# Four-layer graph network on Trainium2: a layernorm's passes ahead of the last LSTM input products, two PSUM copies on another engine, and another order for the last half

## The chip, the cores and the metric

The kernel runs on all 8 cores of one Trainium2 chip. Each core takes 8 of the 64 batches and no core talks to another. The time is device microseconds of the slowest core. Below, PE is TensorE, DVE is VectorE, ACT is ScalarE, POOL is GpSimd and SP is SyncE, and all five run their own instruction lists and meet only at semaphores.

## The reference

`x` is 64 x 128 x 128. Four sublayers follow each other, each as layernorm(x + sublayer(x)) without learned scale:

```
x = _layernorm(x + _L0_gnn_ref(x, ...))   # attention over 256 edges, segment softmax
x = _layernorm(x + _L1_gnn_ref(x, ...))   # two graph convolutions, then 4 LSTM sweeps over windows of 1..4 nodes
x = _layernorm(x + _L2_gnn_ref(x, ...))   # two graph convolutions, (x + relu(h)) * 0.5
x = _layernorm(x + _L3_gnn_ref(x, ...))   # causal-masked attention with adj as bias, then @ Wo
```

What the change touches is the last step of layer L1 (the LSTM's sweep over windows of 4 nodes, and the layernorm behind it) and the whole of the last layernorm:

```
q, k, v = split(x @ Wqkv); scores = q k^T / sqrt(128) + adj; attn = softmax(where(causal, scores, -1e30))
y = attn @ v @ Wo;  x = (r - mean(r)) / sqrt(var(r) + 1e-5)   with r = x + y
```

## The kernel before

A core's 8 batches are two groups g of 4; in the later layers each group is two halves h of 2 batches, so the unit of work is a 128 x 256 tile. Everything stays on the chip between the first loads and the output tile `o_s`. The order of the work is written out by hand, engine by engine: each engine's block is a list of calls, and each call begins with a wait on a semaphore.

**The LSTM.** `STEPS` are the 10 cell updates (sweep p = 1..4, step s < p), and `UNITS` is the order of the 20 pairs (step, group). The last three are (9, 0), (8, 1), (9, 1): the last step of group 0, then the last but one and the last of group 1. For a unit PE does the products with the last hidden state (`hidden_part`, four matmuls), then already the products of the next step with its input (`input_part`, four matmuls, which need no new state). ACT applies tanh to the gates (L908) and to the cell (L917), and DVE does the rest (L1154, L1157, L1159 and L1169, which writes `hid` or the final `h_quads`).

**Second layernorm, group 0.** Behind unit (8, 1) PE adds the residual: `residual(0)` (L641, four passes for two matmuls; all float32 matmuls show two weight loads and two matmuls here) and `with_h(0)` (L648), which waits for the `h_quads` of unit (9, 0). DVE takes the statistics of the sum (L1116, L1119, L1200) between its work for unit (8, 1) and that for unit (9, 1).

**Attention.** PE does, for each half: queries (L726), scores (L732), values (L738), mask (L714), the turn of the probabilities (L746) and the product with the values (L752). DVE takes the row maxima (L1256) and copies the values out of PSUM (`keep_attention_values`, L1261, four copies). ACT copies the queries (L942), does the exponentials (L949) and copies the turned probabilities (`keep_pT`, L954).

**Last layernorm.** For each half DVE does `result` (L1273, two tiles), `result_stats` (L1204, two tiles) and `collect` (L1210, two tiles); ACT makes the inverse root from it (`half_root`: L884, L887). Group 0 is scaled on POOL (`first_results`, L420, four tiles). Of group 1, tiles 0 and 1 are scaled by ACT (`shifted_results`, L959), for which DVE first makes the shift (`minus_mean`, L1128), and tiles 2 and 3 by DVE (L1123). SP sends group 0 when POOL is done (L320) and group 1 when both ACT and DVE are (L323), and waits for both landings; that ends the kernel.

## Time and profile before

| | before |
|---|---|
| median of 3 runs | 114.56 us (114.2 to 115.09) |
| the profiled execution's own time | 114.39 us |
| its span on the slowest core (core 6) | 112.7 us (cores: 111.6 to 112.7) |
| PE busy, weight loads busy | 101.5 us (90%), 84.4 us (75%) |
| DVE, ACT, POOL busy | 69.3, 68.2, 23.7 us |
| chain that ended last | PE 57%, DVE 20%, ACT 11%, DMA 5%, issue 2% |
| HBM read and written | 4.28 MB, 0.52 MB |
| granted TensorE clock, mean | 0.980 to 0.994 |

The span is the time from a core's first to its last instruction; the device time has 1.7 us around it. The chain that ended last is followed back from the last instruction: at each step to what released it, or to the instruction before it on its engine. An engine's busy share alone doesn't tell whether it is waited for.

### The profile page before, as it was taken

The page shows a single profiled execution, that of the slowest core. Times are in us where ns is not written, and L with a number is a line of the kernel's source. Part 1 is how long each engine was busy: PE and PEld are TensorE (multiplying, and loading weights), DVE is VectorE, ACT ScalarE, POOL GpSimd, SP SyncE. Part 2 cuts the span into 40 slices and gives each one's busy share as a digit, 9 for nine tenths or more (in the row PEclk, how much of TensorE's full clock was granted, in tenths as well). Part 3 has the DMA queues.
Part 4 walks back from the last instruction along what each step waited for, and adds up shares of the span by engine and source line. Part 5 has one row for each costly group of instructions (what it writes and reads, how often), then busy time and mean ns, then how long its engine had stood idle before and what let it go on. Part 6 is the DMA issues. An engine that isn't in the chain of part 4 may idle for free.

```text
span 112.7 us, 1894 instructions; the slowest of 8 cores (111.6 to 112.7 us)
## 1 busy us (share of the span) xinstructions
PE 101.5 (90%) x662; PEld 84.4 (75%) x662; DVE 69.3 (61%) x244; ACT 68.2 (61%) x189; POOL 23.7 (21%) x52
## 2 busy tenths in 40 slices
PE   6998998999899999899989998999979999999700
PEld 2377876598599346689979997999968999989600
DVE  0672984999920225446375748566785667978970
ACT  3017988022656889468676876877567263486751
POOL 6747500100000006600000000000065305050460
PEclk9999999999999999999999999999999999999996
DMA  2999991000000000000000000000000000000004
GB/s 66 151 300 309 311 344 45 0 3 0 0 0 6 0 3 3 0 0 0 0 0 6 0 0 0 0 0 6 0 0 0 3 0 0 6 0 3 0 0 186
DMA packets 2314, 4.93 MB, mean 44 GB/s; under 512 B 512, under 2 KB 896, under 8 KB 2304
## 3 DMA queue, kind: packets, MB, share of 16 engines
q1 hardware_dynamic: 2016, 4.74, 14.2%
q8 instruction: 5, 0.08, 0.3%
q10 hardware_dynamic: 288, 0.07, 0.3%
q14 instruction: 5, 0.04, 0.1%
HBM read 4.28 MB, written 0.52 MB: 43 GB/s over the span
## 4 chain that ended last, share of the span: by engine, by line
PE 57%; DVE 20%; ACT 11%; DMA 5%; issue 2%; SPq 1%; ACTq 0%; DVEq 0%
PE ps L623 22%; PE ps L442 5%; DMA we<-early 5%; ACT gate_t L908 4%; DVE wv L1077 2%; PE ps L501 2%; DVE stats L1116 2%; ACT tanh_c L917 2%; PE ps L648 2%; PE ps L613 2%; PE ps L691 2%; PE ps L704 2%; PE ps L732 2%; PE ps L681 2%; PE ps L699 2%
## 5 line engine op out<-in xcount | busy, mean ns | idle before, releaser
L908 ACT ACTIVATE gate_t<-ps,gate_bias 128x128 f32<-128x128 f32 (+3 forms) x72 | 25.3, 421 | 4.6 <-PE ps L623 4.0
L623 PE MATMUL ps<-hid,lw 128*128 128x128 f32 (+2 forms) x96 | 15.2, 307 | 0.5 <-DVE hid L1169 0.4
L623 PEld LDWEIGHTS ps<-hid,lw 128*128 128x128 f32 x96 | 13.4, 191 | 1.5 <-DVE hid L1169 1.1
L623 PE MATMUL ps<-h_all,lw 128*128 128x256 f32 (+1 forms) x40 | 11.9, 450 | 0.0
L623 PEld LDWEIGHTS ps<-h_all,lw 128*128 128x128 f32 x40 | 7.5, 188 | 4.5 <-issue 3.3
L917 ACT ACTIVATE tanh_c<-gate_t 128x128 f32<-128x128 f32 (+2 forms) x18 | 6.2, 344 | 7.2 <-DVE gate_t L1159 6.3
L623 PE MATMUL ps<-h_quads,lw 128*128 128x128 f32 x60 | 7.9, 278 | 0.5 <-DVE h_quads L1169 0.5
L404 POOL TENSOR_TENSOR rstd<-var_eps,mhalf 128x4 f32<-128x4 f32 x1 | 1.0, 1040 | 34.1 <-DVE var_eps L1200 34.1
L884 ACT ACTIVATE log_var<-moments,ln_eps 128x2 f32<-128x2 f32 (+1 forms) x12 | 3.5, 293 | 7.6 <-DVE moments L1210 5.0
L623 PEld LDWEIGHTS ps<-h_quads,lw 128*128 128x128 f32 x60 | 7.2, 192 | 0.9 <-DVE h_quads L1169 0.9
L623 PE MATMUL ps<-h_thirds,lw 128*128 128x168 f32 x44 | 7.2, 311 | 0.4 <-DVE h_thirds L1169 0.4
L1154 DVE SCALAR_TENSOR_TENSOR input_gated<-gate_t 128x128 f32<-128x128 f32 (+2 forms) x12 | 3.9, 327 | 5.6 <-ACT gate_t L908 5.6
L623 PEld LDWEIGHTS ps<-h_thirds,lw 128*128 128x128 f32 x44 | 6.7, 188 | 0.7 <-issue 0.6
L454 PE MATMUL ps<-warm 128*128 128x512 bf16 x18 | 6.0, 500 | 1.1 <-DVE warm L1006 1.1
L1169 DVE SCALAR_TENSOR_TENSOR hid<-gate_t,tanh_c 128x128 f32<-128x128 f32 (+2 forms) x12 | 3.9, 328 | 4.9 <-ACT tanh_c L917 4.9
L393 POOL COPY h_thirds<-h_all 128x168 f32<-128x168 f32 x2 | 1.2, 614 | 23.6 <-DVE h_all L1169 23.6
L1151 DVE SCALAR_TENSOR_TENSOR gate_t<-gate_t 128x512 f32<-128x512 f32 (+3 forms) x8 | 3.7, 456 | 3.4 <-ACT gate_t L908 3.3
L454 PEld LDWEIGHTS ps<-warm 128*128 128x128 bf16 x18 | 2.1, 123 | 4.1 <-issue 2.4
L1123 DVE TENSOR_SCALAR x<-ps,moments,rstd 128x128 f32<-128x128 f32 x12 | 4.2, 402 | 1.6 <-ACT rstd L887 1.6
L414 POOL TENSOR_SCALAR x<-u_s,moments,rstd 128x128 f32<-128x128 f32 x4 | 3.1, 792 | 8.5 <-ACT rstd L887 8.5
L1143 DVE TENSOR_SCALAR h_all<-ps 128x512 f32<-128x512 f32 x1 | 0.7, 692 | 6.1 <-PE ps L613 6.1
L877 ACT ACTIVATE y_s<-ps 128x512 f32<-128x512 f32 x2 | 1.2, 598 | 5.3 <-PE ps L586 5.3
(212 smaller groups left out, 240.8 us busy)
## 6 DMA issues: line engine op xcount, KB each, us to landing
lw<-lstm_w SPq DMA_DIRECT2D x3, 512.0 KB, 11.0
wl<-late SPq DMA_DIRECT2D x1, 704.0 KB, 10.2
xT<-xt SPq DMA_DIRECT2D x2, 256.0 KB, 5.2
x<-xn SPq DMA_DIRECT2D x1, 512.0 KB, 7.5
out<-o_s SPq DMA_DIRECT2D x2, 256.0 KB, 2.3
we<-early SPq DMA_DIRECT2D x1, 256.0 KB, 6.1
lw<-lstm_w SPq DMA_DIRECT2D x1, 256.0 KB, 7.8
rb<-row_bias SPq DMA_DIRECT2D x1, 192.0 KB, 6.0
```

What stands on the lines that cost most here:

```text
L414: nc.gpsimd.tensor_scalar(tile(x3[:, g, :], b), tile(u_s[:, g, :], b), moments[:, 2, g, b, 0:1], rstd[:, 2, g, b:b + 1], ALU.subtract, ALU ...
L442: m = mm(tile(dst, b), tile(src_s, b), w, start=start, stop=True, skip_group_check=not start)
L454: mm(at, warm[:], per_group_row(warm[:]), start=True, stop=True)
L501: m = mm(bank(g, 2 + half)[:, b * E:(b + 1) * E], part[:, g * GRP + 2 * half + b, :], endsT, start=part is q_hi and b == 0, stop=part is q ...
L623: m = mm(gate_at(k, g, q), lw[:, mat, q, :], h, start=opens and opens_bank(k, q), stop=True, skip_group_check=True)
L884: activation(log_var[:, j, g, of], moments[:, j, g, of, 1], ACT.Ln, bias=ln_eps[:, 0:1] if j == 2 else ln_eps[:, 1:2]).then_inc(S["root_ok ...
L908: m = activation(gate_out(k, g, q), gate_at(k, g, q), ACT.Tanh, scale=0.5 if p == 1 else 0.25, bias=gate_bias[:, p - 1, q:q + 1])
L917: activation(tanh_of(k, g), cell_of(k, g), ACT.Tanh, scale=0.5).then_inc(S["l_tanh"], 1)
L1123: return v.tensor_scalar(tile(dst, b), src(b), moments[:, j, g, b, 0:1], rstd[:, j, g, b:b + 1], ALU.subtract, ALU.mult)
L1151: v.scalar_tensor_tensor(out=cell, in0=i, scalar=1.0, in1=gg, op0=ALU.add, op1=ALU.mult).then_inc(S["l_cell"], 1)
L1154: v.scalar_tensor_tensor(out=input_gated[:, g, 0:w], in0=i, scalar=1.0, in1=gg, op0=ALU.add, op1=ALU.mult)
L1169: return v.scalar_tensor_tensor(out=out, in0=one, scalar=1.0, in1=other, op0=ALU.add, op1=ALU.mult)
```

## The change

Four edits, all of them to lists of calls:

1. PE, at unit (8, 1): `residual(0)` and `with_h(0)` stand ahead of `input_part(9, 1)` and no longer behind it.
2. The values of group 0 are copied by ACT (`first_values`, a new semaphore `v3f_ok`); DVE keeps the two copies of group 1 (`second_values`).
3. The last layernorm: on DVE `result_stats(1, 0)`, `collect(3, 0, 1)` and `collect(3, 1, 0)` stand ahead of `inverse_sums(1, 1)` and `result(1, 1)`, and `minus_mean` stands ahead of `collect(3, 1, 1)`. On ACT `keep_pT(1, 1)` stands ahead of `half_root(3, 0, 0)`, and `shifted_results` ahead of `half_root(3, 1, 1)`.
4. SP sends group 1 as two transfers of two batches, the first when ACT's two tiles are ready and the second when DVE's are.

```diff
--- before.py
+++ after.py
@@ -192,12 +192,12 @@
                  "z_mm z_ok l_ok v_mm vhi_ok v_ok logit_mm diff_ok exp_ok ext_mm ext_ok total_mm vd_mm wv_ok y_mm y_ok r1_mm "
                  "x1_ok ax1_mm ax1_ok ax1v_ok h2v_ok maskhi_ok masklo_ok h1_mm h1_ok ah1_mm ah1_ok h2_mm h2_ok rs_mm rs_ok rsrows_ok w3_mm w3_ok "
                  "bias_ok half_ok lws_ok even3_ok even4_ok l_gate l_ig l_f l_cell l_tanh l_h r2_mm x2_ok turned_mm turned_ok "
-                 "h1T_mm h1T_ok n2_mm n2_ok conv_mm x3v_ok x3p_ok x3T_mm x3T_ok q3_mm q3_ok v3_mm v3_ok sc_mm max_ok p_ok "
+                 "h1T_mm h1T_ok n2_mm n2_ok conv_mm x3v_ok x3p_ok x3T_mm x3T_ok q3_mm q3_ok v3_mm v3_ok v3f_ok sc_mm max_ok p_ok "
                  "pT_mm pT_ok zz_mm mv_ok root_ok shift_ok out_ok outp_ok outs_ok").split()
         S = {n: sem(n) for n in names}
         s_xt = [sem(f"s_xt{g}") for g in range(G)]
         s_lw = [sem(f"s_lw{k}") for k in range(SKIPS)]
-        d_out = [sem(f"d_out{g}") for g in range(G)]
+        d_out = [sem(f"d_out{k}") for k in range(G + 1)]
 
         def bank(g, k):
             return ps[:, 4 * g + k, :]
@@ -318,11 +318,12 @@
                     sp.dma_start(wl[:], late).then_inc(S["s_late"], 16)
             sp.wait_ge(S["outp_ok"], GRP)
             sp.dma_start(out[:, 0:GRP, :], by_batch(o_s[:, 0, :])).then_inc(d_out[0], 16)
-            sp.wait_ge(S["outs_ok"], GRP // 2)
-            sp.wait_ge(S["out_ok"], GRP // 2)
-            sp.dma_start(out[:, GRP:2 * GRP, :], by_batch(o_s[:, 1, :])).then_inc(d_out[1], 16)
-            for g in range(G):
-                sp.wait_ge(d_out[g], 16)
+            for h, ready in enumerate(("outs_ok", "out_ok")):
+                sp.wait_ge(S[ready], GRP // 2)
+                sp.dma_start(out[:, GRP + 2 * h:GRP + 2 * h + 2, :],
+                             one_half(o_s[:, 1, :], h).rearrange("p (b n) -> p b n", b=2)).then_inc(d_out[1 + h], 16)
+            for landed in d_out:
+                sp.wait_ge(landed, 16)
 
 
         @block.gpsimd
@@ -660,11 +661,11 @@
                     hidden_part(k, g)
                 else:
                     input_part(k, g, before)
-                if not is_final(k):
-                    input_part(k + 1, g, before)
                 if (k, g) == UNITS[-2]:
                     residual(0)
                     with_h(0)
+                if not is_final(k):
+                    input_part(k + 1, g, before)
             residual(1)
 
 
@@ -740,7 +741,7 @@
                 m.then_inc(S["v3_mm"], 1)
 
             def turn_probabilities(g, h):
-                pe.wait_ge(S["v3_ok"], half_number(g, h))
+                pe.wait_ge(S[("v3f_ok", "v3_ok")[g]], h + 1)
                 for b in range(2):
                     pe.wait_ge(S["p_ok"], 2 * half_number(g, h) + b - 1)
                     m = nc.tensor.transpose(tile(work_bank(g, h), 2 + b), tile(p3[:, g, :], 2 * h + b), ident[:])
@@ -949,6 +950,10 @@
                     activation(tile(p3[:, g, :], b), tile(turn_bank(g, h), 2 + b % 2), ACT.Exp, bias=nmax[:, r:r + 1],
                                accum_out=rowsum[:, r:r + 1]).then_inc(S["p_ok"], 1)
 
+            def first_values(h):
+                act.wait_ge(S["v3_mm"], half_number(0, h))
+                copy(one_half(v3[:, 0, :], h), work_bank(0, h)[:, 0:HALF]).then_inc(S["v3f_ok"], 1)
+
             def keep_pT(g, h):
                 act.wait_ge(S["pT_mm"], half_number(g, h))
                 copy(one_half(pT[:, g, :], h), work_bank(g, h)[:, HALF:BANK]).then_inc(S["pT_ok"], 1)
@@ -976,20 +981,22 @@
             keep_queries(0, 1)
             half_root(2, 1, 1)
             exponentials(0, 0)
+            first_values(0)
             keep_queries(1, 0)
             exponentials(0, 1)
             keep_pT(0, 0)
+            first_values(1)
             keep_queries(1, 1)
             exponentials(1, 0)
             keep_pT(0, 1)
             keep_pT(1, 0)
             exponentials(1, 1)
+            keep_pT(1, 1)
             half_root(3, 0, 0)
-            keep_pT(1, 1)
             half_root(3, 0, 1)
             half_root(3, 1, 0)
+            shifted_results()
             half_root(3, 1, 1)
-            shifted_results()
 
 
         @block.vector
@@ -1256,9 +1263,9 @@
                 v.tensor_reduce(nmax[:, r:r + 2], turn_bank(g, h)[:, HALF:BANK].rearrange("p (b n) -> p b n", b=2),
                                 AX_X, ALU.max, negate=True).then_inc(S["max_ok"], 1)
 
-            def keep_attention_values(g, h):
-                dve.wait_ge(S["v3_mm"], half_number(g, h))
-                v.tensor_copy(one_half(v3[:, g, :], h), work_bank(g, h)[:, 0:HALF]).then_inc(S["v3_ok"], 1)
+            def second_values(h):
+                dve.wait_ge(S["v3_mm"], half_number(1, h))
+                v.tensor_copy(one_half(v3[:, 1, :], h), work_bank(1, h)[:, 0:HALF]).then_inc(S["v3_ok"], 1)
 
             def inverse_sums(g, h):
                 dve.wait_ge(S["p_ok"], 2 * half_number(g, h))
@@ -1305,32 +1312,30 @@
             collect(2, 1, 1, s11)
             row_maxima(0, 0)
             keep_x3T(1, 0)
-            keep_attention_values(0, 0)
-            keep_attention_values(0, 1)
             row_maxima(0, 1)
             keep_x3T(1, 1)
             i00 = inverse_sums(0, 0)
             i01 = inverse_sums(0, 1)
             row_maxima(1, 0)
-            keep_attention_values(1, 0)
+            second_values(0)
             r00 = result(0, 0, i00)
             s00 = result_stats(0, 0, r00)
             row_maxima(1, 1)
             collect(3, 0, 0, s00)
-            keep_attention_values(1, 1)
+            second_values(1)
             i10 = inverse_sums(1, 0)
             r01 = result(0, 1, i01)
             r10 = result(1, 0, i10)
             s01 = result_stats(0, 1, r01)
+            s10 = result_stats(1, 0, r10)
+            collect(3, 0, 1, s01)
+            collect(3, 1, 0, s10)
             i11 = inverse_sums(1, 1)
-            collect(3, 0, 1, s01)
             r11 = result(1, 1, i11)
-            s10 = result_stats(1, 0, r10)
             s11 = result_stats(1, 1, r11)
-            collect(3, 1, 0, s10)
-            collect(3, 1, 1, s11)
             dve.wait_ge(S["rstd_ok"], 8 + half_number(1, 0))
             minus_mean(3, 1, shift[:, 1, 0:2], slice(0, 2)).then_inc(S["shift_ok"], 1)
+            collect(3, 1, 1, s11)
             dve.wait_ge(S["rstd_ok"], 8 + half_number(1, 1))
             for b in range(2, GRP):
                 normalise_tile(3, 1, b, tiles(r4[:, 1, :]), o_s[:, 1, :]).then_inc(S["out_ok"], 1)
```

PE at the end of the LSTM, in program order; `hid` rows are hidden parts, `h_quads,lw` rows input parts, `ident` rows the residual and `half_ident` rows `with_h`. Before:

```order
L623 MATMUL ps<-hid,lw 128x128 x4
L623 MATMUL ps<-h_quads,lw 128x128 x4
L623 MATMUL ps<-hid,lw 128x128 x8
L623 MATMUL ps<-h_quads,lw 128x128 x4
L641 MATMUL ps<-x,ident 128x256 x2
L648 MATMUL ps<-half_ident,h_quads 128x128 x4
L623 MATMUL ps<-hid,lw 128x128 x4
```

And the same place now:

```order
L624 MATMUL ps<-hid,lw 128x128 x4
L624 MATMUL ps<-h_quads,lw 128x128 x4
L624 MATMUL ps<-hid,lw 128x128 x8
L642 MATMUL ps<-x,ident 128x256 x2
L649 MATMUL ps<-half_ident,h_quads 128x128 x4
L624 MATMUL ps<-h_quads,lw 128x128 x4
L624 MATMUL ps<-hid,lw 128x128 x4
```

The last four input products moved from ahead of the residual to directly ahead of the last hidden part.

DVE in the last layernorm, from `inverse_sums(1, 0)` on; `r` rows are `result`, `rinv` rows `inverse_sums`. Before:

```order
L1266 RECIPROCAL rinv<-rowsum 128x2
L1273 SCALAR_TENSOR_TENSOR r<-ps,rinv,x_56 128x128 x4
L1204 BN_STATS stats<-r 128x6 x2
L1266 RECIPROCAL rinv<-rowsum 128x2
L1210 BN_AGGR moments<-stats 128x2 x2
L1273 SCALAR_TENSOR_TENSOR r<-ps,rinv,x_56 128x128 x2
L1204 BN_STATS stats<-r 128x6 x4
L1210 BN_AGGR moments<-stats 128x2 x4
L1128 SCALAR_TENSOR_TENSOR shift<-moments,rstd 128x2
L1123 TENSOR_SCALAR o_s<-r,moments,rstd 128x128 x2
```

Now:

```order
L1273 RECIPROCAL rinv<-rowsum 128x2
L1280 SCALAR_TENSOR_TENSOR r<-ps,rinv,x_56 128x128 x4
L1211 BN_STATS stats<-r 128x6 x4
L1217 BN_AGGR moments<-stats 128x2 x4
L1273 RECIPROCAL rinv<-rowsum 128x2
L1280 SCALAR_TENSOR_TENSOR r<-ps,rinv,x_56 128x128 x2
L1211 BN_STATS stats<-r 128x6 x2
L1135 SCALAR_TENSOR_TENSOR shift<-moments,rstd 128x2
L1217 BN_AGGR moments<-stats 128x2 x2
L1130 TENSOR_SCALAR o_s<-r,moments,rstd 128x128 x2
```

Two more statistics and two more aggregations now stand ahead of the last result (the `r` row with x2), and the shift stands ahead of the last two aggregations.

SP's list at its end, as the difference between the two:

```order
 L316 DMA lw<-lstm_w 128x1024 x2
 L320 DMA out<-o_s 128x512
-L323 DMA out<-o_s 128x512
+L323 DMA out<-o_s 128x256 x2
 L63 UNCONDITIONAL_BRANCH
```

Three transfers instead of two go through SP, the first of them still that of group 0.

## Rows read from the trace of the kernel before

**Rows 1.** Chain that ended last, in time order (start us, us, what), core 6

```profile
79.96 0.90 DVE stats L1116 x4
...
82.94 1.16 PE ps L648 x8
...
107.51 0.78 DVE stats L1204 x4
```

**Rows 2.** Timeline 76 to 83 us: start, us, engine, line, operation [idle before <-releaser]

```profile
77.00 0.97 PEld L623 LDWEIGHTS ps<-h_quads,lw 128*128 128x128 f32 x8
...
77.43 1.12 ACT L908 ACTIVATE gate_t<-ps,gate_bias 128x128 f32<-128x128 f32 x4
77.55 0.29 DVE L1169 SCALAR_TENSOR_TENSOR h_quads<-gate_t,tanh_c 128x128 f32<-128x128 f32 x1 [0.38 <-ACT tanh_c L917]
77.89 0.73 PEld L641 LDWEIGHTS ps<-x,ident 128*128 128x128 f32 x4
...
78.07 0.29 DVE L1154 SCALAR_TENSOR_TENSOR input_gated<-gate_t 128x128 f32<-128x128 f32 x1 [0.22 <-ACT gate_t L908]
...
78.65 1.08 PEld L648 LDWEIGHTS ps<-half_ident,h_quads 128*128 128x128 f32 x8
...
79.32 0.29 DVE L1169 SCALAR_TENSOR_TENSOR hid<-gate_t,tanh_c 128x128 f32<-128x128 f32 x1 [0.38 <-ACT tanh_c L917]
79.66 0.97 PEld L623 LDWEIGHTS ps<-hid,lw 128*128 128x128 f32 x8
...
79.96 0.89 DVE L1116 BATCH_NORM_STATS2 stats<-ps 128x6 f32<-128x128 f32 x4 [0.35 <-PE ps L648]
80.41 1.14 ACT L908 ACTIVATE gate_t<-ps,gate_bias 128x128 f32<-128x128 f32 x4 [1.13 <-PE ps L623]
...
81.38 0.28 DVE L1154 SCALAR_TENSOR_TENSOR input_gated<-gate_t 128x128 f32<-128x128 f32 x1
```

**Rows 3.** Timeline 99 to 103 us, the values' copies and what waits

```profile
99.33 0.98 DVE L1261 COPY v<-ps 128x256 f32<-128x256 f32 x2
...
99.90 0.36 PEld L746 LDWEIGHTS ps<-ident,p 128*128 128x128 f32 x2
...
100.32 0.38 ACT L942 ACTIVATE q<-ps 128x256 f32<-128x256 f32 x1 [0.47 <-PE ps L726]
...
100.87 0.14 PEld L721 LDWEIGHTS ps<-ident,x 128*128 128x128 f32 x1 [0.26 <-POOL x L414]
```

**Rows 4.** Timeline 105 to 111 us, the last layernorm and SP's issues

```profile
105.73 0.37 ACT L954 COPY pT<-ps 128x256 f32<-128x256 f32 x1
105.82 3.24 POOL L420 TENSOR_SCALAR o_s<-r,moments,rstd 128x128 f32<-128x128 f32 x4 [5.01 <-ACT rstd L887]
...
106.47 0.15 DVE L1266 RECIPROCAL rinv<-rowsum 128x2 f32<-128x2 f32 x1
106.58 0.25 DVE L1210 BATCH_NORM_AGGREGATE moments<-stats 128x2 f32<-128x6 f32 x2
...
106.90 0.61 DVE L1273 SCALAR_TENSOR_TENSOR r<-ps,rinv,x 128x128 f32<-128x128 f32 x2
...
108.91 0.28 ACT L884 ACTIVATE log_var<-moments,ln_eps 128x2 f32<-128x2 f32 x1
...
109.09 0.35 SPq L320 DMA_DIRECT2D out<-o_s  x1
...
109.33 0.86 ACT L959 ACTIVATE o_s<-r,shift,rstd 128x128 f32<-128x128 f32 x2
109.46 0.60 DVE L1123 TENSOR_SCALAR o_s<-r,moments,rstd 128x128 f32<-128x128 f32 x2 [0.26 <-ACT rstd L887]
...
110.22 0.34 SPq L323 DMA_DIRECT2D out<-o_s  x1
```

**Rows 5.** Stretches behind the first output issue: last columns PEclk, DMA share, GB/s

```profile
109.93:110.73 0.80, 0.00 (x0) 0.00 (x0) 0.14 (x1) 0.27 (x1) 0.00 (x0) 0.94 0.85 328
...
111.06:111.81 0.75, 0.00 (x0) 0.00 (x0) 0.00 (x0) 0.00 (x0) 0.00 (x0) 0.50 0.91 350
```

## The prediction

> **What bounds the kernel now.** I read the chain that ended last first, then the timelines of its three stretches that the change touches, and the windows behind the last issue. The chain runs over PE for 57% of the span. At the LSTM's end it leaves PE at 79.96 us for DVE's four statistics of the second layernorm, 0.90 us [rows 1]; from 82.94 on it is PE alone for some 21 us; at 107.51 it is DVE's statistics of the last layernorm [rows 1], and from a little ahead of them to the end only that layernorm's short operations, its transfer and the end. So a shortening counts in full where DVE holds up the last LSTM unit and in the last 6 us, and counts for nothing on DVE or ACT in between, unless PE waits for it.
>
> In the first stretch the reader is to see two things. DVE is free of unit (8, 1) at 79.32 + 0.29 = 79.61 but begins the statistics at 79.96, since `with_h(0)` on PE is only then done: 0.35 us idle. And ACT begins the gates of unit (9, 1) at 80.41, while DVE begins that unit at 81.38, 0.97 us later; in the unit ahead the same step follows 77.43 at 78.07, 0.64 us later [rows 2]. DVE is 0.33 us late there, by the statistics.
>
> **Edit 1, the layernorm's passes ahead.** Nothing is added. In the new order PE's residual takes the place of the input products at 77.00, and its four weight loads and the next wait take 78.65 - 77.89 = 0.76, so `with_h(0)` could load at 77.76. It needs the `h_quads` that DVE writes until 77.55 + 0.29 = 77.84 [rows 2], with a handover of about 0.04: it loads at 77.88, a hole of 0.12 us on PE. Its statistics began 79.96 - 78.65 = 1.31 behind its first load; the loads after a hole follow 0.1 faster, so 1.2 to 1.3 behind 77.88 is 79.1 to 79.2, before DVE is free. The statistics then begin right behind the `hid` row, at about 79.52 (operations of DVE follow each other some 0.2 after a start), 0.44 earlier than 79.96, and DVE is ready for unit (9, 1) at 80.94. Now ACT binds: 80.41 + 0.64 = 81.05 to 81.07, against 81.38. That is 0.31 us at the first operation and 0.25 to 0.28 at the last of the unit, since the third gate comes by ACT's own pace. The moved input products cost nothing by themselves: `with_h(0)` from 77.88 takes 0.89, the eight input loads 77.89 - 77.00 = 0.89, so the last hidden part can load at 79.66, which is where it stands [rows 2] and where its own `hid` arrives. The cover is exact to a few hundredths; a hole larger by x costs x less of the gain. Bounds: 0.15 (the hole reaches ACT) to 0.35 (all of DVE's idle). I take **0.28 us gained**, and since PE is the chain from there to 104 us, and the work of the other engines moves with it, it is kept.
>
> **Edit 2, the values.** DVE loses two copies, 0.98 us; ACT gains two. ACT's row for a copy of that size is 0.37 [rows 4]. The first goes behind the exponentials (0, 0), which end 0.47 ahead of the queries at 100.32, at 99.85; ACT overlaps operations by about 0.1, so the copy runs from 99.74 to 100.11, ahead of the queries. PE's turn of the probabilities loaded at 99.90 and now waits for this copy until about 100.15: 0.25 late at the first load, some 0.14 at the second, which had waited for the probabilities anyway. What comes next on PE is the mask and the turn of group 1's second half, whose second tile waits for POOL until 100.87 with 0.26 idle [rows 3]. The 0.14 is inside that hole, so it costs nothing; without POOL's wait it would cost 0.14. DVE's row maxima (0, 1) move 0.8 earlier, but their exponentials are queued behind the queries at 100.32 on ACT, so nothing comes of it. The second copy lies in ACT's idle time before the next queries. I take **0**, bounds -0.1 to +0.15.
>
> **Edit 3, ACT's order.** `keep_pT(1, 1)` ran at 105.73 [rows 4] and the turn that releases it ended about then, so moving it up gives 0 to 0.05. The root of half (0, 0) goes behind it: the copy's 0.35, the logarithm's 0.32 and the exponential's 0.20 end at 106.60, and POOL, which started 0.10 behind that root, starts at 106.70 where it started at 105.82. With its 3.24 us it ends at 109.94, and SP's first issue goes from 109.09 to 109.96.
>
> **Edit 3, DVE's order.** DVE got to the reciprocal of half (1, 1) at 106.47 and to its result at 106.90, as PE was done [rows 4]. Now two statistics stand first (half of the 0.78 for four [rows 1], 0.39), then two pairs of aggregations (0.25 for one pair [rows 4], overlapped some 0.3 for both), then the reciprocal 0.15 and its handover 0.04: 107.35, against 106.90, **0.45 later**, bounds 0.3 and 0.65. The result takes 0.61 with 0.03 handover, two statistics 0.39: the shift stands at 108.39 to 108.55. ACT scales tiles 0 and 1 from 108.59; its second starts 0.38 after, and 0.38 later, at 109.35, the last root begins. Before, DVE's last two tiles began 109.46 - 108.91 = 0.55 behind that root's start and took 0.60 [rows 4]: now 109.90 to 110.50, against 110.06. Tiles 0 and 1 are ready at 109.45 instead of 110.19. So of group 1 one half is 0.7 earlier, the other 0.45 later.
>
> **Edit 4, SP.** The order is group 0, first half, second half. Group 0 is issued at 109.96, each issue takes 0.35 and about 0.04 to the next: 110.35 and 110.74. Both halves are ready by then (109.45, 110.50), so **POOL's lateness and the issues set the end**, not DVE. The last issue stood at 110.22, 0.52 earlier. Before, data flowed 0.84 behind an issue (109.09 to 109.93), 256 KB in 0.80 and 0.75 at 328 and 350 GB/s, until 111.81 [rows 5]. Now group 0 flows from 110.80 to 111.57; the halves, 0.37 to 0.40 each, are issued early enough to follow without a gap, and the last data is there at 112.3 to 112.4: 0.5 to 0.6 later. I take **0.52 us lost**. Two things bound it: 0.17, if the last half needs no room behind the others (110.74 + 0.84 + 0.40 = 111.98 against 111.81), and 0.6.
>
> The Trainium skill, DMA: Bandwidth & Descriptors, "Anatomy of one DMA", gives a DMA a fixed cost of about 2.0 us and bytes at 436 GB/s, each for itself. As an estimate from that page, 256 KB would take 2.60 from the issue and 128 KB 2.30, so the end would move by 0.52 - 0.30 = 0.22, and the kernel would come out at 114.5. No row shows a DMA of 128 KB to HBM, and the span ends 112.7 - 110.22 = 2.5 behind the issue of 256 KB, all the program's closing included.
>
> **The sum.** -0.28 + 0 + 0.52 = +0.24 us: the profiled execution's 114.39 becomes 114.6 and its span 112.7 becomes 112.9. The median of before is 0.17 above the profiled time, so the median becomes 114.56 + 0.24 = **114.8 us**.
>
> **The rivals.**
> - *The halves don't queue.* The last half lands as if alone: +0.17 - 0.28 = -0.11, 114.45 us. For it: the ready half leaves early and each is half as long. Against it: 256 KB keep the DMA engines busy for 85 to 91% of their window [rows 5], so three transfers issued 0.39 apart must stand in line.
> - *The front gains nothing.* PE's hole makes the last hidden part late by as much as DVE wins: 0 + 0.52, 115.1 us. Against it: 0.12 us of hole meets 0.33 of lateness.
> - *ACT's copies hold PE up.* If the turn is later than POOL's hole, 0.15 is added for each of the two copies: 115.1 us.
> - *Slower by over 1%.* The halves move 1 KB per partition instead of 2 KB. If that were bound by the piece and not by the bytes, each half would still take 0.78: 0.78 more, 115.6 us. It passes +1% (115.7) where a half takes 0.85 or more. Against it: the 328 and 350 GB/s don't look like a limit by pieces, but no row shows the smaller ones.
> - *Faster by over 1%.* This would want 1.2 us; the whole idle time of DVE and PE at the two places is 0.35 + 0.26. Nothing shows it.
>
> **How the numbers follow.** Forecast (114.6 to 115.0) 0.55, halves that don't queue 0.17, front or copies worse (about 115.1) 0.16, halves slow (115.4 to 115.8) 0.08, something faster 0.04. The runs of before spread from 114.2 to 115.09, which a median of a few runs carries too. The range takes in the first three cases and the lower part of the fourth: 114.2 to 115.4. About 1% is what a measurement of this kernel can tell from no change; by these cases faster 0.04, the same 0.89, slower 0.07.
>
> **What would show it.** Right: no idle time before the second layernorm's statistics, and the last unit's first DVE operation 0.64 to 0.66 behind the gates' start; PE's wait for POOL at about the same length or shorter; the last result 0.45 later than the last product's end; POOL's last tile behind 109.6 (109.94 less 0.28), ahead of ACT's and DVE's last; three issues about 0.39 apart; data of the three without a gap. Wrong: a hole before the last hidden part of over 0.1; PE waiting for ACT's value copies longer than POOL's wait; a half taking 0.6 us or more; or the last issue coming before 110.3.

## The result and the profile after

| | before | changed |
|---|---|---|
| median | 114.56 us (22 runs, 3 of them shown above) | 114.81 us (22 runs) |
| ratio, 95% interval | | 1.0027 (1.0014 to 1.0040) |
| span of the profiled execution, slowest core | 112.7 us | 113.4 us (cores: 112.1 to 113.4) |
| DVE, ACT busy | 69.3, 68.2 us | 68.7, 68.7 us |
| chain that ended last | PE 57%, DVE 20%, DMA 5% | PE 55%, DVE 22%, DMA 6% |

The change makes the kernel 0.3 us slower, clear of noise and well under 1%. The forecast was +0.24 us; the medians differ by 0.25 and the ratio makes it 0.31. The slowest core of the profiled execution is now core 7, and cores differ by up to a microsecond before the LSTM starts, so times are compared below from a mark that all versions have: the start of the DVE row that writes the last `h_quads`, at 82.59 us in the trace of the kernel before, core 6, and at 82.82 in that of the changed kernel, core 7. "Behind the mark" is the time since then, as the median of the eight cores; from core to core these differ by 0.02 us or less up to the issues.

The timeline at the end of the LSTM in the changed kernel, core 7, answers to [rows 2]:

```profile
77.47 0.73 PEld L642 LDWEIGHTS ps<-x,ident 128*128 128x128 f32 x4
...
78.37 0.97 PEld L649 LDWEIGHTS ps<-half_ident,h_quads 128*128 128x128 f32 x8 [0.17 <-DVE h_quads L1176]
...
79.26 0.97 PEld L624 LDWEIGHTS ps<-h_quads,lw 128*128 128x128 f32 x8
...
79.80 0.29 DVE L1176 SCALAR_TENSOR_TENSOR hid<-gate_t,tanh_c 128x128 f32<-128x128 f32 x1 [0.38 <-ACT tanh_c L918]
80.00 0.89 DVE L1123 BATCH_NORM_STATS2 stats<-ps 128x6 f32<-128x128 f32 x4
80.15 0.97 PEld L624 LDWEIGHTS ps<-hid,lw 128*128 128x128 f32 x8
...
80.91 1.14 ACT L909 ACTIVATE gate_t<-ps,gate_bias 128x128 f32<-128x128 f32 x4 [1.15 <-PE ps L624]
...
81.57 0.29 DVE L1161 SCALAR_TENSOR_TENSOR input_gated<-gate_t 128x128 f32<-128x128 f32 x1
...
82.82 0.29 DVE L1176 SCALAR_TENSOR_TENSOR h_quads<-gate_t,tanh_c 128x128 f32<-128x128 f32 x1 [0.38 <-ACT tanh_c L918]
```

DVE's 0.35 us of idle time ahead of the statistics are gone; they start 0.20 behind the start of `hid`. The first operation of the last unit stands 81.57 - 80.91 = 0.66 behind the gates, where it stood 0.97 behind. PE does wait for `h_quads`, for 0.17 us where 0.12 was forecast, but the last hidden part still loads 0.06 behind the end of its `hid` (80.15 against 79.80 + 0.29), as before. From the end of `hid` to the mark it is 2.73 us instead of 2.98.

The timeline of the last layernorm, same core, answers to [rows 4]:

```profile
105.95 0.37 ACT L959 COPY pT<-ps 128x256 f32<-128x256 f32 x1 [0.42 <-PE ps L747]
106.22 0.30 ACT L885 ACTIVATE log_var<-moments,ln_eps 128x2 f32<-128x2 f32 x1
106.29 0.86 DVE L1211 BATCH_NORM_STATS2 stats<-r 128x6 f32<-128x128 f32 x4
...
106.85 3.12 POOL L421 TENSOR_SCALAR o_s<-r,moments,rstd 128x128 f32<-128x128 f32 x4 [5.81 <-ACT rstd L888]
107.07 0.37 DVE L1217 BATCH_NORM_AGGREGATE moments<-stats 128x2 f32<-128x6 f32 x4
...
107.59 0.61 DVE L1280 SCALAR_TENSOR_TENSOR r<-ps,rinv,x 128x128 f32<-128x128 f32 x2
...
109.99 0.35 SPq L320 DMA_DIRECT2D out<-o_s  x1
110.22 0.60 DVE L1130 TENSOR_SCALAR o_s<-r,moments,rstd 128x128 f32<-128x128 f32 x2 [1.21 <-ACT rstd L888]
110.38 0.92 SPq L323 DMA_DIRECT2D out<-o_s  x2
```

Behind the mark, the last result starts at 107.59 - 82.82 = 24.77 us, where it started at 106.90 - 82.59 = 24.31; POOL starts at 24.03 instead of 23.23; the first issue stands at 27.17 instead of 26.49. The windows behind that issue (the last two columns are the DMA share and GB/s), same core, answer to [rows 5]:

```profile
110.78:112.52 1.74, 0.00 (x0) 0.00 (x0) 0.05 (x1) 0.00 (x0) 0.00 (x0) 0.50 0.83 301
112.52:113.42 0.90, 0.00 (x0) 0.00 (x0) 0.00 (x0) 0.00 (x0) 0.00 (x0) 0.50 0.00 0
```

301 GB/s for 1.74 us are the 512 KB of the whole output: the three transfers flow without the gap of 0.33 us that stood between the two of before.

### The profile page after: what moved, and what is told of

It is laid out like the page before. It is cut to its first block, busy times and chain, and to the rows that moved or that the text cites. A ratio compares the mean times of both kernels' runs of the same rounds, so it can differ in the third digit from the quotient of the medians.

```text
span 113.4 us, 1894 instructions; the slowest of 8 cores (112.1 to 113.4 us)
## 1 busy us (share of the span) xinstructions
PE 101.4 (89%) x662; PEld 84.2 (74%) x662; DVE 68.7 (61%) x242; ACT 68.7 (61%) x191; POOL 23.8 (21%) x52
## 4 chain that ended last, share of the span: by engine, by line
PE 55%; DVE 22%; ACT 11%; DMA 6%; issue 2%; SPq 1%; DVEq 0%; ACTq 0%
PE ps L624 21%; DMA we<-early 6%; ACT gate_t L909 6%; PE ps L443 5%; DVE wv L1084 2%; PE ps L502 2%; DVE r L1280 2%; ACT tanh_c L918 2%; PE ps L649 2%; PE ps L614 2%; PE ps L692 2%; PE ps L682 2%; PE ps L705 2%; PE ps L700 2%; DVE stats L1211 2%
```

## The experiments

The theory after the result: the front gives 0.25, ACT's copies cost nothing, and the loss of the tail is not DVE's lateness alone but that group 0's transfer starts late and those of group 1 queue behind it. The rival: each edit of the tail costs its own lateness, and POOL's is hidden. Each version was compared with the kernel before on the same chip. The versions were run on several chips, so two versions are compared by their ratios. In the summary, issue and data times are behind the mark, and the last column runs from the mark to the end of the span, each in one profiled execution:

| version | ratio (95% interval) | first issue | last issue | last data | end |
|---|---|---|---|---|---|
| before | 1 | 26.49 | 27.63 | 29.31 | 30.14 |
| changed | 1.0027 (1.0014, 1.0040) | 27.17 | 28.04 | 29.65 | 30.72 |
| edit 1 alone | 0.9978 (0.9965, 0.9991) | 26.49 | 27.63 | 29.31 | 30.27 |
| edit 2 alone | 0.9998 (0.9988, 1.0008) | 26.49 | 27.62 | 29.31 | 30.20 |
| edit 3 alone | 1.0041 (1.0028, 1.0054) | 27.18 | 28.10 | 29.79 | 30.72 |
| edit 4 alone | 1.0017 (1.0009, 1.0026) | 26.49 | 28.01 | 29.49 | 30.46 |
| changed, root (0, 0) back | 0.9997 (0.9986, 1.0008) | 26.74 | 27.96 | 29.34 | 30.32 |
| changed, order of before | 1.0007 (0.9993, 1.0020) | 26.49 | 28.00 | 29.49 | 30.43 |
| own order, first try | 1.0043 (1.0025, 1.0062) | 27.39 | 27.85 | 29.77 | 30.78 |
| edit 2, first copy doubled | 1.0016 (0.9999, 1.0033) | 26.62 | 27.76 | 29.44 | 30.27 |
| own order, second try | 0.9968 (0.9945, 0.9990) | 26.80 | 27.26 | 29.19 | 30.13 |
| root's move alone | 1.0031 (1.0007, 1.0055) | 27.17 | 27.75 | 29.57 | 30.56 |
| DVE's order alone | 1.0019 (0.9995, 1.0044) | 26.74 | 28.02 | 29.71 | 30.62 |
| own order, third try | 0.9956 (0.9939, 0.9974) | 26.49 | 27.28 | 28.98 | 29.94 |

**The four edits, one at a time.** The hunks are those of the diff ahead of the prediction. Edit 1 alone:

```diff
-                if not is_final(k):
-                    input_part(k + 1, g, before)
                 if (k, g) == UNITS[-2]:
                     residual(0)
                     with_h(0)
+                if not is_final(k):
+                    input_part(k + 1, g, before)
```

> Before with edit 1 alone (residual and with_h of group 0 ahead of the last input products). My theory: DVE's statistics start right behind its hid operation and the end moves by -0.25 us (-0.2 to -0.3), about 114.3 where before is 114.56; from hid of unit (8, 1) (end) to the final h_quads (start) 2.73 us instead of 2.99. Rival (PE's hole eats it): 0, and the last hidden part loads 0.1 or more behind its hid.

Measured: ratio 0.9978, -0.25 us; 2.73 us from `hid` to the mark. The tail behind the mark is that of before to the last issue and the last data. So the gain is made in front of the mark and kept.

Edit 2 alone, with the wait, the copies and the calls that belong to it:

```diff
-                pe.wait_ge(S["v3_ok"], half_number(g, h))
+                pe.wait_ge(S[("v3f_ok", "v3_ok")[g]], h + 1)
...
             exponentials(0, 0)
+            first_values(0)
...
             keep_pT(0, 0)
+            first_values(1)
...
-            keep_attention_values(0, 0)
-            keep_attention_values(0, 1)
```

> Before with edit 2 alone (values of group 0 copied by ScalarE). My theory: 0.0 us (within 0.1): the turn of the probabilities loads some 0.14 later, and PE's wait for POOL before the second turn of group 1 shrinks by as much. Rival (PE is held up): +0.15 to +0.3 us, with POOL's wait unchanged. Rival (row maxima earlier help): -0.1 to -0.3 us, the last product with the values ending earlier against the final h_quads.

Measured: 0.9998. What PE's weight loads waited for between 97 and 106 us in this version (core 2; us in total, times, longest):

```profile
PEld ps L752 <- ACT pT L958: 0.7, 1, 0.7
PEld ps L746 <- ACT v L954: 0.3, 1, 0.3
PEld ps L721 <- POOL x L414: 0.2, 1, 0.2
```

The first row is the last product's wait for its pT, which the kernel before has too (0.65 us). PE waits 0.28 for the values' copy, and its wait for POOL falls from 0.26 to 0.16. The last pT stands at 23.13 behind the mark, where it stood at 23.14.

Edit 3 alone is the hunk of DVE from `s01` on, as in the changed kernel. ACT's part:

```diff
+            keep_pT(1, 1)
             half_root(3, 0, 0)
-            keep_pT(1, 1)
             half_root(3, 0, 1)
             half_root(3, 1, 0)
+            shifted_results()
             half_root(3, 1, 1)
-            shifted_results()
```

> Before with edit 3 alone (DVE's and ScalarE's order in the last layernorm), one transfer for group 1 as before. My theory: the result of half (1, 1) begins 0.46 us later, DVE's last tiles end 0.53 later, POOL's last tile 0.68 later; the single transfer of group 1 goes 0.53 later and has the DMA engines to itself, so +0.5 us (0.4 to 0.6). Rival (POOL's lateness counts by itself): +0.7 us or more. Rival (the order is neutral and the split costs): +0.1 or less.

Measured: 1.0041, +0.47 us. The single transfer of group 1 goes at 28.10, 0.47 later, and its last data are 0.48 later. The first issue is 0.69 later.

Edit 4 alone, SP's hunk:

```diff
-            sp.dma_start(out[:, GRP:2 * GRP, :], by_batch(o_s[:, 1, :])).then_inc(d_out[1], 16)
+            for h, ready in enumerate(("outs_ok", "out_ok")):
+                sp.wait_ge(S[ready], GRP // 2)
+                sp.dma_start(out[:, GRP + 2 * h:GRP + 2 * h + 2, :],
...
```

> Before with edit 4 alone (group 1 as two transfers of 128 KB). My theory: the first half goes at the old time, the second 0.47 us later (an issue of 128 KB takes 0.43); as it is half as long, its data end only 0.1 to 0.2 us later, so +0.15 us (0.05 to 0.3). Rival (each DMA has its fixed time and the size counts for 0.3 per 128 KB): +0.47 - 0.30 = +0.17, the same to measurement, but the landing is then 0.3 shorter than the 2.02 us of a 256 KB one. Rival (the split is the whole loss of the change): +0.5 us.

Measured: 1.0017, +0.20 us. SP's timeline of this version, core 3:

```profile
108.66 0.35 SPq L320 DMA_DIRECT2D out<-o_s  x1
109.79 0.82 SPq L323 DMA_DIRECT2D out<-o_s  x2
```

The second half can only go when the first is issued, 0.39 us later, although DVE's tiles were ready at 27.47, ahead of ACT's at 27.60. The ratios of the single edits sum to -0.22 - 0.02 + 0.41 + 0.17 = +0.34%, and the changed kernel has +0.27%: the intervals don't tell the two apart. The last data do: edits 3 and 4 alone have them 0.48 and 0.18 later, both in the changed kernel only 0.34. There ACT's tiles are ready at 26.94, so the first half goes right behind group 0; against edit 3 alone the last data come 0.14 earlier, at the same end (30.72).

**What of the tail costs.** One call is moved back in the changed kernel:

```diff
             exponentials(1, 1)
+            half_root(3, 0, 0)
             keep_pT(1, 1)
-            half_root(3, 0, 0)
             half_root(3, 0, 1)
```

> The changed kernel with ScalarE's half_root(3, 0, 0) back ahead of keep_pT(1, 1), so that POOL starts group 0 at the old time. If the lateness of POOL and the queue of three transfers set the changed kernel's end: the first issue 0.4 us earlier, the last issue unchanged (DVE's tiles are ready at 28.00 us behind the final h_quads, against the issue at 28.04), the data of the last half no longer behind others, so -0.35 us against the changed kernel (about 114.3 where before is 114.3). Rival (DVE's late tiles set it alone): within 0.1 of the changed kernel, 114.6.

Measured: 0.9997, 0.34 us under the changed kernel by the two ratios (0.30% of 114.3), whose intervals don't touch. DVE's order is as late as before this move (the last result again at 24.77), and the last issue is 0.08 earlier. The first issue is 0.43 earlier, and the last data with it 0.31. The rival, that DVE's tiles set the end alone, is out. POOL's rows of this version, core 1, show why the first issue is not back at 26.49 but at 26.74:

```profile
105.16 1.57 POOL L421 TENSOR_SCALAR o_s<-r,moments,rstd 128x128 f32<-128x128 f32 x2 [5.00 <-ACT rstd L888]
107.08 1.57 POOL L421 TENSOR_SCALAR o_s<-r,moments,rstd 128x128 f32<-128x128 f32 x2 [0.36 <-ACT rstd L888]
```

POOL starts at the old time, but its second pair waits 0.36 us for the root of half (0, 1), whose `collect` DVE's order has moved behind two more statistics.

In "changed, order of before" all of edit 3 is taken back and edits 1, 2 and 4 stay; against the changed kernel:

```diff
-            keep_pT(1, 1)
             half_root(3, 0, 0)
+            keep_pT(1, 1)
...
             s01 = result_stats(0, 1, r01)
-            s10 = result_stats(1, 0, r10)
-            collect(3, 0, 1, s01)
-            collect(3, 1, 0, s10)
             i11 = inverse_sums(1, 1)
+            collect(3, 0, 1, s01)
             r11 = result(1, 1, i11)
+            s10 = result_stats(1, 0, r10)
...
```

> The changed kernel with DVE's and ScalarE's order of the last layernorm as before (edits 1, 2 and 4). If the parts measured alone add up: -0.25 + 0 + 0.20 = -0.05 us against before. Rival (they don't: the split is free only when the halves are ready apart, as in the changed kernel): the same number, but then the split's cost in the changed kernel must be 0, which this run and the one of edit 3 alone give by difference.

Measured: 1.0007, +0.08 us against -0.05 expected; the interval takes both in. The last data, 29.49, are those of edit 4 alone. The version with root (0, 0) back has DVE's order and the same three transfers, and its last data are at 29.34: with the split in place DVE's order costs nothing, and what edit 3 costs in the changed kernel is the root's move.

The same move made in the kernel before, and nothing else:

```diff
-            half_root(3, 0, 0)
             keep_pT(1, 1)
+            half_root(3, 0, 0)
```

> Before with one call moved: ScalarE's half_root(3, 0, 0) behind keep_pT(1, 1), nothing else. Theory (POOL's lateness counts through the queue of transfers): POOL starts 0.8 later, its last tile 0.68 later (27.15 behind the final h_quads), the first issue with it, the last issue unchanged or nearly (27.63), and its data wait for those of group 0: +0.2 us (0.1 to 0.3). Rival (a late POOL is hidden, since group 1 is still later): 0. Rival (it gains, as the copy comes sooner): -0.05 or better.

Measured: 1.0031, +0.35 us with a wide interval (0.08 to 0.63 us), which takes in the 0.2 expected; the last data are 0.26 later. Of these, 0.12 are the last issue's own: DVE's shift (L1128), for which ACT's tiles wait, takes 0.37 us in this version where it took 0.16, on all cores, and why is open. The other 0.14 are not explained by the last issue. So POOL's lateness is not hidden, although group 1 is issued after it. POOL's and SP's rows of this version, core 3:

```profile
106.48 3.12 POOL L420 TENSOR_SCALAR o_s<-r,moments,rstd 128x128 f32<-128x128 f32 x4 [5.81 <-ACT rstd L887]
...
109.63 0.35 SPq L320 DMA_DIRECT2D out<-o_s  x1
...
110.20 0.34 SPq L323 DMA_DIRECT2D out<-o_s  x1
```

and the window of its data: 512 KB without a gap.

```profile
110.43:112.03 1.60, 0.00 (x0) 0.00 (x0) 0.00 (x0) 0.00 (x0) 0.00 (x0) 0.50 0.86 326
```

The counterpart is DVE's part of edit 3 in the kernel before, with ACT's root (0, 0) left where it was:

```diff
             s01 = result_stats(0, 1, r01)
+            s10 = result_stats(1, 0, r10)
+            collect(3, 0, 1, s01)
+            collect(3, 1, 0, s10)
             i11 = inverse_sums(1, 1)
-            collect(3, 0, 1, s01)
             r11 = result(1, 1, i11)
-            s10 = result_stats(1, 0, r10)
```

> Edit 3 without that call's move: DVE's order and ScalarE's shifted_results ahead of the last root. Theory: the last result 0.46 later, DVE's tiles end at 27.93 behind the final h_quads, the issue of group 1 0.4 later (28.03), its data alone: +0.4 us (0.3 to 0.5), so that nearly all of edit 3's cost with one transfer is DVE's. Rival (it is the root's move): +0.1 or less.

Measured: 1.0019, with a wide interval that takes 1 in; the last data are 0.40 later, at 29.71. By the last data either part of edit 3 alone costs, 0.26 and 0.40, and both together 0.48, little more than the larger one and not the sum: their ways to the end run side by side.

**The buffer on PE.** Edit 2 with one more copy of the same PSUM half, into a tile that nothing reads, ahead of the first:

```diff
                 act.wait_ge(S["v3_mm"], half_number(0, h))
+                if h == 0:
+                    copy(ax1[:, 0, 0:HALF], work_bank(0, h)[:, 0:HALF])
```

> Edit 2 alone with the first copy of the values preceded by one more of the same size into an unused tile, 0.28 us longer on ScalarE. If POOL's wait is a buffer of 0.26 us, of which edit 2 uses 0.14: PE's turn is 0.42 late instead of 0.14 and passes the buffer by about 0.15, so the last pT is 23.27 to 23.30 us behind the final h_quads instead of 23.13, and the kernel +0.15 us. Rival (there is no buffer, the chain goes over other engines): 23.13 as before. Rival (all counts): +0.4.

Measured: the last pT stands at 23.26 behind the mark instead of 23.13, and the last result, POOL's start, both issues and the last data move by 0.12 to 0.13 with it; the ratio, 1.0016, agrees but doesn't decide. PE's waits between 97 and 106 us (core 5):

```profile
PEld ps L752 <- ACT pT L960: 0.7, 1, 0.7
PEld ps L746 <- ACT v L956: 0.6, 1, 0.6
```

POOL's wait is gone from the list: it was the buffer. Twice the copy costs 0.13 us in the trace where one costs nothing.

**A better order.** If the last result's statistics are what counts, DVE should do the statistics of (1, 0) in the time in which it waits for PE, and the last result at once behind them. First try, with edit 1:

```diff
+            i11 = inverse_sums(1, 1)
             s01 = result_stats(0, 1, r01)
-            i11 = inverse_sums(1, 1)
-            collect(3, 0, 1, s01)
-            r11 = result(1, 1, i11)
             s10 = result_stats(1, 0, r10)
+            r11 = result(1, 1, i11)
+            collect(3, 0, 1, s01)
+            collect(3, 1, 0, s10)
             s11 = result_stats(1, 1, r11)
-            collect(3, 1, 0, s10)
             collect(3, 1, 1, s11)
```

> Edit 1, and an order of my own for DVE's last layernorm: inverse_sums(1, 1) ahead of result_stats(0, 1), then result_stats(1, 0), then result(1, 1) at once, and only then the aggregations of (0, 1) and (1, 0); ScalarE as before, one transfer for group 1, values on DVE. My theory (what counts is how soon the last result and its statistics come, and statistics fit into DVE's wait for PE): the last result at most 0.1 later than before, the last aggregation 0.35 to 0.45 earlier, the last issue as much, and 0.25 + 0.3 to 0.4 in all: -0.6 us (-0.45 to -0.7), about 113.75 where before is 114.3. Rival (the first transfer is in the way of the second): only -0.4.

Measured: 1.0043, slower by 0.49 us where I expected 0.6 faster. DVE did what was planned: the last result at 24.32, its tiles ready at 27.12 instead of 27.47. But POOL's and SP's rows, core 0, show what I had left out:

```profile
105.13 1.57 POOL L420 TENSOR_SCALAR o_s<-r,moments,rstd 128x128 f32<-128x128 f32 x2 [5.01 <-ACT rstd L887]
107.63 1.62 POOL L420 TENSOR_SCALAR o_s<-r,moments,rstd 128x128 f32<-128x128 f32 x2 [0.93 <-ACT rstd L887]
...
109.28 0.35 SPq L320 DMA_DIRECT2D out<-o_s  x1
109.75 0.36 SPq L323 DMA_DIRECT2D out<-o_s  x1
```

`collect(3, 0, 1)` had slipped behind the last result, POOL waits 0.93 us for its second pair, and SP, which issues group 0 first, holds group 1 back until 27.85.

In the second try `collect(3, 0, 1)` stands ahead of the last result, behind both statistics; against the first try:

```diff
             s10 = result_stats(1, 0, r10)
-            r11 = result(1, 1, i11)
             collect(3, 0, 1, s01)
+            r11 = result(1, 1, i11)
             collect(3, 1, 0, s10)
```

> Like the order of my own before it, but with collect(3, 0, 1) ahead of the last result, so that POOL's second pair isn't late: edit 1, inverse_sums(1, 1) ahead of result_stats(0, 1), then result_stats(1, 0), collect(3, 0, 1), result(1, 1), collect(3, 1, 0), and the rest as before. Theory (group 0's way over POOL must come first on SP, and only then does an earlier DVE count): first issue 26.49 us behind the final h_quads as before, the last result 0.15 to 0.2 later than before, the last issue 0.25 to 0.35 earlier than before (27.3 instead of 27.63), the whole -0.5 us against before (-0.4 to -0.6), 0.3 better than edit 1 alone. Rival (the transfer of group 1 waits behind that of group 0): -0.25 to -0.35, no better than edit 1 alone.

Measured: 0.9968. The last issue is 0.37 earlier than in the kernel before and the last data only 0.12: POOL still waits 0.41 for its second pair, the first issue is at 26.80, and the data flow without a gap behind it. The rival was right about the data. By the ratio this try gains 0.37 us, between the two expectations, and its interval overlaps that of edit 1 alone.

In the third try DVE's list is that of before as far as `collect(3, 0, 1)`; edit 1 stays. Against the kernel before:

```diff
             collect(3, 0, 1, s01)
-            r11 = result(1, 1, i11)
             s10 = result_stats(1, 0, r10)
-            s11 = result_stats(1, 1, r11)
+            r11 = result(1, 1, i11)
             collect(3, 1, 0, s10)
+            s11 = result_stats(1, 1, r11)
             collect(3, 1, 1, s11)
```

> Edit 1, and DVE's last layernorm as before up to collect(3, 0, 1), so that POOL and the first transfer are not late at all; only behind it result_stats(1, 0) moves ahead of result(1, 1), and collect(3, 1, 0) behind that result. Theory (both ways to the end count: group 0's transfer must start as before, and the last tiles must come earlier): first issue 26.49 us behind the final h_quads, the last result 0.25 later than before, the last tiles and the last issue 0.2 to 0.25 earlier (27.4), the last data 0.2 to 0.3 earlier (29.0 to 29.1 against 29.31), the whole -0.25 - 0.25 = -0.5 us against before, ratio 0.9957, and 0.25 under edit 1 alone. Rival (the landing behind the last data takes back what the data win): no more than edit 1 alone, ratio 0.998.

Measured: 0.9956 (0.9939 to 0.9974), 0.5 us faster than the kernel before and 0.8 faster than the changed one. Against edit 1 alone the last data are 0.33 earlier, at 28.98, but the intervals of the two ratios overlap, so that this gain is shown by the trace and not by the time. The timeline of the last layernorm, core 2 (the mark is at 82.23):

```profile
105.46 3.24 POOL L420 TENSOR_SCALAR o_s<-r,moments,rstd 128x128 f32<-128x128 f32 x4 [5.00 <-ACT rstd L887]
...
106.22 0.25 DVE L1210 BATCH_NORM_AGGREGATE moments<-stats 128x2 f32<-128x6 f32 x2
106.39 0.45 DVE L1204 BATCH_NORM_STATS2 stats<-r 128x6 f32<-128x128 f32 x2
...
106.76 0.59 DVE L1273 SCALAR_TENSOR_TENSOR r<-ps,rinv,x 128x128 f32<-128x128 f32 x2
...
107.27 0.24 DVE L1210 BATCH_NORM_AGGREGATE moments<-stats 128x2 f32<-128x6 f32 x2
107.42 0.46 DVE L1204 BATCH_NORM_STATS2 stats<-r 128x6 f32<-128x128 f32 x2
...
108.73 0.35 SPq L320 DMA_DIRECT2D out<-o_s  x1
...
109.52 0.34 SPq L323 DMA_DIRECT2D out<-o_s  x1
```

POOL and the first issue stand as before; behind the last result two statistics and four aggregations are left instead of four and four, and the aggregations of (1, 0) no longer stand behind the last statistics.

## Why the prediction was right, and where its terms were off

The sum came out at +0.24 us, and +0.31 was measured (0.27% of 114.56). The mechanism is the forecast one, a front that gains and a queue of transfers that loses more. That the sum came so near is in part luck, as the last two steps show. By its steps:

- **Edit 1**, 0.28 gained: 0.25. The mechanism came as worked out, ACT's pace of 0.66 included. PE's hole of 0.17 us didn't reach the last hidden part, so that rival is out.
- **Edit 2**, 0: 0. The copy's delay stands inside PE's wait for POOL, and the doubled copy showed how far that goes. One sign of being wrong came true all the same: PE waits longer for the copy (0.28) than it waited for POOL (0.26). The sign was badly chosen. The second load of the turn now follows 0.05 us behind the first, where it stood 0.21 behind, so that only 0.10 of the 0.28 reach POOL's wait, which falls to 0.16.
- **DVE's order**, last result 0.45 later: 0.46.
- **ACT's order**, POOL's start 0.88 later and its end too: this step missed in size. It starts 0.80 later, since the logarithm follows the copy after 0.27 and not 0.35, and it ends only 0.68 later, since its second pair no longer waits for a root (3.12 us instead of 3.24).
- **The last issue**, 0.52 later: 0.41. POOL's end is 0.2 earlier than forecast, and the issues of the halves, right behind another one, take 0.43 to 0.45 instead of 0.35. So it was not POOL and the issues alone: DVE's tiles end at 28.00, 0.04 ahead of the last issue at 28.04. That part of the step was wrong, it is a tie of the two. Of its signs, POOL's last tile does end ahead of DVE's but not of ACT's (27.14 against 26.94), which the prediction's own working had at 109.94 and 109.45; and the issues stand 0.39 and 0.48 apart.
- **The last data**, 0.5 to 0.6 later: 0.34, for the first issue was 0.68 late and not 0.87. The term of 0.52 for the end still came out near, because the span ends 0.58 later: behind the last data there are 1.07 us to the end, instead of 0.83. Two errors of 0.2 cancel, and that is luck. The second one was not forecast, and what makes it is open: in the profiled executions of all versions this stretch is 0.83 to 1.07, with the kernel before at the short end and the changed one at the long end, so scatter has a part in it.
- **Halves bound by the piece**, the rival of over 1%: out. The 512 KB of the three transfers took 1.74 us where the two of the root's move alone took 1.60, so halving cost about 0.1 us and not 0.78.

The queue is the step that decides, and the table gives its rule. Without a gap, the last data stand 2.38 to 2.48 behind the first issue (changed, the root's move alone, first and second try of an own order); where the last issue comes late enough to find the engines free, 1.68 to 1.70 behind it for 256 KB (before, edits 1 to 3 each alone, DVE's order alone, third try) and 1.38 for 128 KB (root back). For two halves issued 0.39 apart on free engines the second reads 1.48 (edit 4 alone). The upper end of the first, 2.48, is the changed kernel's own and the only case with three transfers in a row; those with two have 2.38 to 2.40. So its last data, at 29.65, are placed by the first issue: 27.17 + 2.39 = 29.56, and 0.09 more with the halves, where the last issue alone would give 28.04 + 1.38 to 1.48, or 29.42 to 29.52. The two ways are only about 0.1 apart, and what decides between them is the experiment: the single move of `half_root(3, 0, 0)` back, which leaves DVE's lateness, gives the time back. The rival of halves that don't queue wanted a kernel 0.11 us faster than before, and the measured time alone rules it out.

The rival taken from the Trainium skill, DMA: Bandwidth & Descriptors, "Anatomy of one DMA", counts each DMA for itself. The page's formula is a fit to transfers issued by GpSimd, and here SP issues them. Measured from the last issue to SP's release, where the engines were free, 128 KB took 1.90 us (root back) and 256 KB 2.06 to 2.20 (before, edits 1 and 3 alone), where the formula gives 2.30 and 2.60; the measurement decides. The difference by size is between 0.16 and 0.30, up to its 0.30. Counted for itself by the row of before, the last transfer of the second try would have ended at 27.26 + 1.68 = 28.94, and it ended at 29.19: the 0.25 us are the queue. The Trainium skill, DMA: Bandwidth & Descriptors, "Queues, rings and completion order", has each DMA engine take its ring's descriptors in order, and with that these 0.25 us and the windows without a gap (1.74 and 1.60 us for 512 KB) agree.

## What to carry to other kernels

Where two outputs leave through one queue, two ways lead to the end, and the later one counts: the first transfer's start plus all the bytes, and the last transfer's start plus its own. Work both out before moving an operation, and follow a moved operation to the engine that it feeds (here POOL, two steps on), not only to the next one on its own list. Statistics or other work that fills a wait is free only up to the length of that wait, and it must not push back the call that starts another engine.

## What the runs showed of the hardware that I had not expected

- An issue of 128 KB that follows another at once takes longer. SP took 0.43 to 0.45 us for one of 128 KB that stood some 0.04 behind the one ahead (both halves of the changed kernel, the first with root (0, 0) back, the second of edit 4 alone), but 0.33 to 0.34 for one of 128 KB that stood free (the second with the root back, the first of edit 4 alone). The 256 KB issues took 0.34 to 0.36, those of the first and second try, 0.12 behind another's end, included. So it isn't the smaller size that makes it long; what does is open.
- From the last data to SP's release there were 0.36 us (before) to 0.56 us (changed) as the median of the cores, and 0.44 and 0.51 in edits 2 and 1 alone, whose transfers are those of before. So 0.15 us of it is scatter from one execution to the next, and no run tells what the rest hangs on.
- POOL's four tiles took 3.12 us where no wait stood between them and 3.24 where a root was awaited in the middle.
